# A graph convolution whose degree scaling, self loop and bias move to products on TensorE

## The edit

A diagonal matrix of the degrees is made for each graph on GpSimd, and the transpose of the adjacency becomes a product with it; a product of the identity with the same diagonal is added in the same bank for the self loop. ScalarE evicts the result. The bias enters the projection's bank by a product of a constant with two rows that hold its high and low parts (they are built once, on VectorE), and VectorE adds the relu to x straight from PSUM. ScalarE's scaling, GpSimd's addition of the bias and VectorE's addition of the identity are gone; the addition to x comes two steps earlier in the sweep.

```diff
@@ -90,6 +90,7 @@
         maskT = sb("maskT", [P, GRAPHS])
         W2T = sb("W2T", [P, P])
         b2row = sb("b2row", [P, P])
+        b2_rows = sb("b2_rows", [P, P], F32R)
         deg = sb("deg", [P, NG, GW])
         G = sb("G", [P, 2, HEADS * P], F32R)
         Wkq = sb("Wkq", [P, P])
@@ -170,8 +171,8 @@
 
         d_ld = [sem(f"d_adj_landed{i}") for i in range(2)]
         d_pow, d_dscale, d_T, d_adjT = sem("d_pow"), sem("d_scale"), sem("d_transposed"), sem("d_adjT")
-        d_HT, d_HTk, d_o, d_t, d_t1, d_x3 = (sem("d_HT"), sem("d_HT_kept"), sem("d_out"), sem("d_scaled"),
-                                             sem("d_biased"), sem("d_x3"))
+        d_HT, d_HTk, d_o, d_x3 = sem("d_HT"), sem("d_HT_kept"), sem("d_out"), sem("d_x3")
+        d_diag, p_b2 = sem("d_diagonal"), sem("prep_bias_rows")
 
         e_ld = [sem(f"e_adj_landed{i}") for i in range(2)]
         e_M, e_T, e_hi, e_lo = sem("e_mask_values"), sem("e_h_transposed"), sem("e_hT_high"), sem("e_hT_low")
@@ -242,6 +243,10 @@
 
         hd_s, HTd_s = work[6], work[5]
         adjTd_s = sT[:, 0:2 * ROWS].rearrange("p (b j e) -> p b j e", b=2, j=GW)
+
+        def diag_of(g):
+
+            return hT_all[:, g].rearrange("p (j e) -> p j e", e=P)
 
         def sm(h, k):
 
@@ -374,13 +379,14 @@
                 pool.wait_ge(c_sz, t + 1)
                 pool.tensor_tensor(diff[:, b], diff[:, b], gate_z[:, b], ALU.mult).then_inc(c_zd, 1)
 
-            def add_b2(g, b, _):
-
-                pool.wait_ge(d_t, g + 1)
-                t = hT_all[:, g].rearrange("p (j e) -> p j e", e=P)
-                pool.tensor_tensor(t, t, bcast(b2row[:, :]), ALU.add).then_inc(d_t1, 1)
-
-            sweep((STEPS, [(0, h_minus_n)]), (1, [(-4, add_b2), (2, ln_pow(D_PH))]), (3 / NG, [(2, ln_pow(E_PH))]))
+            def diagonal(g, b, _):
+
+                pool.wait_ge(c_T, NG * (STEPS - 1) + g + 1)
+                pool.wait_ge(d_pow, g + 1)
+                pool.tensor_tensor(diag_of(g), bcast(ident[:, :]), deg[:, g].unsqueeze(2).to_broadcast([P, GW, P]),
+                                   ALU.mult).then_inc(d_diag, 1)
+
+            sweep((STEPS, [(0, h_minus_n)]), (1, [(2, diagonal), (2, ln_pow(D_PH))]), (3 / NG, [(2, ln_pow(E_PH))]))
             pool.wait_ge(d_HT, NG)
 
             def shift(u):
@@ -524,6 +530,15 @@
                 dve.scalar_tensor_tensor(ce_rows[:, :], ce[:, :], ident[:, 1:2], ce_rows[:, :].bitcast(F32),
                                          ALU.mult, ALU.add).then_inc(p_ce, 1)
 
+                dve.tensor_copy(b2_rows[:, :], b2row[:, :]).then_inc(p_b2, 1)
+                dve.wait_ge(p_b2, 1)
+                dve.tensor_tensor(b2row[:, :], b2row[:, :], b2_rows[:, :].bitcast(F32), ALU.subtract).then_inc(p_b2, 1)
+                dve.wait_ge(p_b2, 2)
+                dve.tensor_scalar(b2_rows[:, :], b2_rows[:, :].bitcast(F32), ident[:, 0:1], None, ALU.mult).then_inc(p_b2, 1)
+                dve.wait_ge(p_b2, 3)
+                dve.scalar_tensor_tensor(b2_rows[:, :], b2row[:, :], ident[:, 1:2], b2_rows[:, :].bitcast(F32),
+                                         ALU.mult, ALU.add).then_inc(p_b2, 1)
+
                 for b in range(2):
                     last = dve.memset(Y_s[b][:, :, P + 1:P + 2], 1.0)
                 last.then_inc(a_ycol, 1)
@@ -614,17 +629,10 @@
                 last.then_inc(c_x2, 1)
 
 
-            def add_self(g, b, _):
-
-                dve.wait_ge(d_T, g + 1)
-                back(dve, d_HT, g - 1)
-                dve.tensor_tensor(adjTd_s[:, b], ps[:, 6 + b].rearrange("p (j e) -> p j e", e=P), bcast(ident[:, :]),
-                                  ALU.add).then_inc(d_adjT, 1)
-
             def relu_add(g, b, _):
 
-                dve.wait_ge(d_t1, g + 1)
-                dve.scalar_tensor_tensor(x_all[:, g], hT_all[:, g].rearrange("p (j e) -> p j e", e=P), 0.0, x_all[:, g],
+                dve.wait_ge(d_o, g + 1)
+                dve.scalar_tensor_tensor(x_all[:, g], ps[:, b].rearrange("p (j e) -> p j e", e=P), 0.0, x_all[:, g],
                                          ALU.max, ALU.add).then_inc(d_x3, 1)
 
             def constant_rows(g, b, _):
@@ -638,7 +646,7 @@
                                   along(ident[:, GW:2 * GW]), ALU.add).then_inc(e_c, 1)
 
             sweep((STEPS, [(1, split_h), (0, candidate), (-1, new_state), (1, low_g), (-3, to_x)]),
-                  (1, [(-3, constant_rows), (2, ln_stats(D_PH, lambda g, b: dve.wait_ge(c_x2, g + 1))), (-5, relu_add), (0, add_self),
+                  (1, [(-3, constant_rows), (2, ln_stats(D_PH, lambda g, b: dve.wait_ge(c_x2, g + 1))), (-3, relu_add),
                        (1, ln_shift(D_PH, True))]),
                   (3 / NG, [(2, ln_stats(E_PH, lambda g, b: dve.wait_ge(d_x3, g + 1))), (1, ln_shift(E_PH))]))
 
@@ -853,13 +861,11 @@
                 back(act, d_o, g - 1)
                 act.activation(flat(HTd_s[:, b]), ps[:, 2 + b], ACT.Copy).then_inc(d_HTk, 1)
 
-            def scale_o(g, b, _):
-
-                act.wait_ge(d_o, g + 1)
-                for j in range(GW):
-                    last = act.activation(hT_all[:, g, j * P:(j + 1) * P], ps[:, b, j * P:(j + 1) * P], ACT.Copy,
-                                          scale=deg[:, g, j:j + 1])
-                last.then_inc(d_t, 1)
+            def keep_adjT(g, b, _):
+
+                act.wait_ge(d_T, g + 1)
+                back(act, d_HT, g - 1)
+                act.activation(flat(adjTd_s[:, b]), ps[:, 6 + b], ACT.Copy).then_inc(d_adjT, 1)
 
             def apply_e(g, graphs):
                 t, b = g + NG * E_PH, g % 2
@@ -873,7 +879,7 @@
                     last.then_inc(ln_h, 1)
 
             sweep((STEPS, [(1, high_h), (-2, keep_nat), (0, reset), (-3, keep_g), (1, high_g), (0, candidate_and_update)]),
-                  (1, [(-2, keep_HT), (0, ln_apply(D_PH, hd_s, lambda t: back(act, d_HT, t - NG * D_PH - 1), True)), (-3, scale_o)]),
+                  (1, [(-2, keep_HT), (0, keep_adjT), (0, ln_apply(D_PH, hd_s, lambda t: back(act, d_HT, t - NG * D_PH - 1), True))]),
                   (3 / NG, [(0, lambda g, b, _: apply_e(g, range(GW)))]))
 
 
@@ -1108,8 +1114,11 @@
                 back(pe, d_adjT, g - 1)
                 if isinstance(g, int) and g == 0:
                     pe.wait_ge(c_gk, NG * (STEPS - 1))
-                for j in range(GW):
-                    last = pe.transpose(ps[:, 6 + b, j * P:(j + 1) * P], adj4[:, b, j], ident[:, :])
+                pe.wait_ge(d_diag, g + 1)
+                for j in range(GW):
+                    o = ps[:, 6 + b, j * P:(j + 1) * P]
+                    pe.matmul(o, adj4[:, b, j], diag_of(g)[:, j], start=True, stop=False)
+                    last = pe.matmul(o, ident[:, :], diag_of(g)[:, j], start=False, stop=True)
                 last.then_inc(d_T, 1)
 
             def d_agg(g, b, _):
@@ -1127,9 +1136,13 @@
             def d_project(g, b, _):
 
                 pe.wait_ge(d_HTk, g + 1)
-                back(pe, d_t, g - 1)
-                for j in range(GW):
-                    last = pe.matmul(ps[:, b, j * P:(j + 1) * P], HTd_s[:, b, j], W2T[:, :], start=True, stop=True)
+                back(pe, d_x3, g - 1)
+                if isinstance(g, int) and g == 0:
+                    pe.wait_ge(p_b2, 4)
+                pe.matmul(ps[:, b].rearrange("p (j e) -> p j e", e=P), ones2[:, :], bcast(b2_rows[:, :]),
+                          start=True, stop=False)
+                for j in range(GW):
+                    last = pe.matmul(ps[:, b, j * P:(j + 1) * P], HTd_s[:, b, j], W2T[:, :], start=False, stop=j == GW - 1)
                 last.then_inc(d_o, 1)
 
             sweep((STEPS, [(0, gate_products), (-2, c_agg), (-2, last_trans), (-1, step_trans)]),
@@ -1202,7 +1215,7 @@
             pe.wait_ge(p_ce, 4)
             pe.wait_ge(c_x2, NG)
             transpose_he(0)
-            pe.wait_ge(d_t, NG)
+            pe.wait_ge(d_x3, NG)
             pe.wait_ge(d_HTk, NG)
             pe.wait_ge(d_adjT, NG)
 
```

## The program it belongs to

```python
def _L2_gnn_ref(X, adj, W, b):
    adj_hat = adj + jnp.eye(N, dtype=adj.dtype)
    d = jnp.sum(adj_hat, axis=-1) ** (-0.5)
    adj_norm = d[..., :, None] * adj_hat * d[..., None, :]
    H = jnp.matmul(adj_norm, X)
    out = jnp.einsum('bnf,of->bno', H, W) + b
    return jax.nn.relu(out)
...
h = jnp.maximum(_layernorm(x, axis=-1), 0.0)
x = x + _L2_gnn_ref(h, adj, L2_gnn_W, L2_gnn_b)
```

## The kernel as it stood

| | |
|---|---|
| median of 3 runs | 999.85 us (998.98 to 999.87) |
| the profiled execution | 999.65 us, its span 997.8 us |
| mean granted clock of TensorE | 0.981 |
| PE busy | 904.1 us (91%) |
| ACT busy | 782.5 us (78%) |
| DVE busy | 749.1 us (75%) |
| POOL busy | 654.1 us (66%) |

### Its profile

The page is one execution under the profiler, slowest core; times in us unless marked ns, Lnnn a source line. Parts: engine busy times, 40 slices in busy tenths (PEclk is TensorE's granted clock), DMA queues, the critical chain, the costliest instruction groups (busy, mean ns, idle before and its releaser), DMA issues.

```text
span 997.8 us, 18638 instructions
## 1 busy us (share of the span) xinstructions
PE 904.1 (91%) x5433; PEld 768.0 (77%) x5433; DVE 749.1 (75%) x2717; ACT 782.5 (78%) x1581; POOL 654.1 (66%) x560
## 2 busy tenths in 40 slices
PE   4777689999999999999999878499999999999997
PEld 3667568888888888888888677377777788777896
DVE  4798866666666666666689999488888788888885
ACT  3799787777777777777766579499989898898996
POOL 2477535655555656565666657388878888888896
PEclk9999999999999999999999979799999999999999
DMA  7240000000000000000000022000000100000000
GB/s 201 69 131 25 1 1 1 1 1 1 1 1 1 2 1 1 1 1 1 1 1 22 22 68 82 14 14 25 26 26 25 46 26 25 25 25 26 26 25 22
DMA packets 48139, 25.36 MB, mean 25 GB/s; under 512 B 2852, under 2 KB 47607, under 8 KB 48039
## 3 DMA queue, kind: packets, MB, share of 16 engines
q1 hardware_dynamic: 46768, 23.44, 8.3%
q10 hardware_dynamic: 1078, 0.53, 0.2%
q0 software_dynamic: 192, 0.20, 0.1%
HBM read 18.92 MB, written 4.19 MB: 23 GB/s over the span
## 4 chain that ended last, share of the span: by engine, by line
PE 46%; POOL 24%; ACT 10%; DVE 9%; issue 9%; SPq 1%; DMA 1%; POOLq 0%; DVEq 0%; ACTq 0%
POOL edges L396 11%; PE ps L1047 11%; PE ps L1049 11%; PE ps L1048 11%; POOL gT_all L389 6%; PE ps L1100 6%; POOL edges L389 5%; ACT work L733 3%; PE ps L1079 3%; DVE bn L426 2%; ACT hT_all L860 1%; ACT work L779 1%; POOL work L403 1%; DMA hT_all<-in_L_gnn_fc_w 1%; PE ps L1169 1%
## 5 line engine op out<-in xcount | busy, mean ns | idle before, releaser
L371 POOL TENSOR_TENSOR work<-hT_all,work 128x512 f32<-128x512 f32 x80 | 120.6, 1508 | 181.4 <-ACT work L825 181.4
L1047 PE MATMUL ps<-split,gru_w 128*128 128x512 f32 x480 | 197.4, 411 | 1.4 <-DVE split L574 1.4
L1049 PE MATMUL ps<-split,gru_w 128*128 128x512 f32 x480 | 190.1, 396 | 0.0
L1048 PE MATMUL ps<-split,gru_w 128*128 128x512 f32 x480 | 190.0, 396 | 0.0
L1169 PE MATMUL ps<-hT_all,edges 128*128 128x128 f32 x1024 | 141.1, 281 | 11.4 <-ACT edges L895 11.3
L1169 PEld LDWEIGHTS ps<-hT_all,edges 128*128 128x128 f32 x1024 | 125.4, 191 | 22.7 <-ACT edges L895 20.2
L396 POOL TENSOR_TENSOR edges<-edges,small 128x512 f32<-128x512 f32 x128 | 134.4, 1050 | 10.8 <-DVE small L654 10.8
L375 POOL TENSOR_TENSOR work<-work 128x512 f32<-128x512 f32 x80 | 129.1, 1614 | 6.3
L597 DVE SCALAR_TENSOR_TENSOR work<-ps,gate_b,work 128x512 f32<-128x512 f32 x80 | 60.0, 751 | 78.7 <-ACT work L817 78.5
L349 POOL TENSOR_TENSOR rstd<-ve,half 128x4 f32<-128x4 f32 x64 | 66.4, 1038 | 78.7 <-DVE ve L436 59.9
L649 DVE TENSOR_REDUCE small<-edges 128x4 f32<-128x512 f32 x128 | 86.8, 678 | 41.3 <-ACT edges L889 41.0
(11 more groups left out here) (166 smaller groups left out, 2275.5 us busy)
## 6 DMA issues: line engine op xcount, KB each, us to landing
gT_all<-in_adj SPq DMA_DIRECT2D x32, 256.0 KB, 2.9
x_all<-in_x SPq DMA_DIRECT2D x16, 256.0 KB, 3.3
work<-in_adj SPq DMA_DIRECT2D x16, 256.0 KB, 2.8
out_x<-x_all SPq DMA_DIRECT2D x16, 256.0 KB, 2.6
gru_w<-split SPq DMA_DIRECT2D x64, 4.0 KB
gru_w<-gru_w SPq DMA_DIRECT2D x64, 4.0 KB
hT_all<-in_L_gnn_fp_w ACTq DMA_DIRECT2D x1, 512.0 KB, 8.2
hT_all<-in_L_gnn_fc_w SPq DMA_DIRECT2D x1, 512.0 KB, 8.3
```

The costliest lines, as they stand in the source:

```text
L371: pool.tensor_tensor(flat(diff[:, b]), hT_all[:, g], flat(cand_n[:, b]), ALU.subtract).then_inc(c_d, 1)
L1047: pe.matmul(ps[:, bank], hi, split[:, b, src], start=start, stop=False)
L1048: pe.matmul(ps[:, bank], lo, split[:, b, src], start=False, stop=False)
L1049: return pe.matmul(ps[:, bank], hi, split[:, b, src + 1], start=False, stop=stop)
```

## Expected

TensorE was to set the convolution's pace at 4.4 us a group. Keys and queries 6 us later, about 1 us for the bias split and up to 1 us at the GRU's end gave 999.85 + 7.5 = 1007.4 us, range 1002 to 1014.

## Timing with the edit

Slower: a run takes 0.56% more time than it did.

The changed kernel takes 1006.13 us (median of 6 runs, 1003.76 to 1007.38) against 999.86 us before (6 runs, 998.98 to 1002.39). The ratio is 1.0056 with an interval of 1.0038 to 1.0073: it is slower, by 3.8 to 7.3 us. The profiled execution took 1007.13 us, its span is 1004.2 us. It is among the longer of the six, and the one before (999.65 us) among the shorter, so the two traces lie 6.4 us apart (1004.2 - 997.8) where the ratio gives 5.6 us.

The account below looks back on a forecast made before the run.

Parts of the forecast that it names:

- The convolution's term: Graph convolution: with TensorE setting the pace, keys and queries start near 640.5, 6 us later than before.
- The pace of a group: Convolution, four graphs on TensorE: 2.5 - 0.4 + 2.1 + 0.23 = 4.4 us, against 3.02 us before.
- The start of the stage: Convolution's first groups, while VectorE finishes the GRU: part of TensorE's new work fills its idle time.
- the lighter steps: Groups at both ends of the convolution: cost TensorE less than the 12 full steps of 4.4 us; no size given.
- the third group's step: Early in the convolution: TensorE's step for the third group put at 575, with 12 full steps after it.
- The way to a faster kernel: Convolution: full TensorE clock, diagonal products nearer 0.7 us; stage 3 us early, 997 us; faster by over 0.2% given 0.07.
- The end of the stage: Last projection to keys and queries: one VectorE operation replaces scale, bias and relu, so about 2 us remain.
- The GRU's end: End of the GRU: making the diagonals on GpSimd delays it by up to 1 us.
- The setup: Start of the kernel: splitting the bias adds about 1 us.

## Looking back

### Why the prediction was right, and in which steps wrong

**Direction and size.** The prediction said 1007.4 us, slower, with 1002 to 1014 as the range; measured are 1006.13 us against 999.86, 5.6 us by the ratio where 7.5 were foreseen. The reason given was that TensorE, second to ScalarE before, inherits the work of three engines and sets the pace. That is the main cause of the outcome, and it is shown. In the changed kernel TensorE is busy 10.00 us of 10 in the middle of the convolution and its chain has no gap. With the bias product (0.23 us of a group) left out the kernel took 1002.66 us, 4.0 us less by the ratios. With the product for the self loop (0.89 us of a group) left out it took 995.61 us, by the ratios 10.7 us less than the changed kernel and 5.1 us less than the kernel before. With only the two products put into the kernel before (transpose and self loop) it took 1003.63 us, 3.1 us more by the ratio. So the self loop's product of the identity costs more than the whole loss: TensorE spends on it as much as on a real product, and it replaced an addition that VectorE had done before while it evicted. That kernel does less work than either, though, and a working one without the product is not found: with the addition given back to VectorE the kernel took 1008.72 us, as VectorE then set a pace of 3.86 us.

**The size was in part luck.** The prediction added 6 us in the convolution, 1 us in the setup and up to 1 us at the GRU's end. The traces have +2.8, +3.1 and -0.1 us, and +0.6 us in the last layer, for which there was no term. The convolution's term was twice too large, and the setup's too small in the trace.

**The pace of a group was mis-sized.** The prediction put a group at 4.4 us on TensorE: 1.06 us for each of the two new products, and 2.5 us for the work of before, read from TensorE's busy share. The trace of the changed kernel has 3.80 us. The 1.06 us is the time from the first issue to the end of the last of eight instructions; when the next group of products follows at once, its start comes 0.89 us after the last one's. The part between, 0.17 us, overlaps. The two new products are thus 1.8 us and not 2.1, and the work of before without its transposes, two products as well, 1.8 and not 2.1. That is 0.6 us too much a group and 7 us over twelve groups, which took 45.7 us. The Trainium skill, page "TensorE: Matmul & The Clock Gate", section "Step-by-step: what each phase is for", says the same, that the drain of one product overlaps the fill of the next; the trace agrees, with single instructions recorded at 0.27 us that follow each other every 0.11. What should have been read was the distance of neighbouring starts in the chain of waits, not the length of the group in the timeline or the busy share.

**The start of the stage and the lighter steps were mis-sized the other way.** The prediction put the third group's step at 575. In the changed kernel that group's products with the diagonals start at 578.9, which is 575.8 once the setup's 3.1 us are taken off; the first step that holds all four products comes at 581.6. The idle time there was not filled as counted on: TensorE stood still 2.18 us for the second group's diagonals, which GpSimd makes behind its last GRU step, and then ran at half speed from 575.0 to about 578.3. Pairs of instructions followed every 0.43 us, not every 0.22, with a granted clock of 0.83 over the ten microseconds. The kernel before waited and ran at the lower clock there too (0.55 between 570 and 580), so the first projection comes only 1.4 us later than before, counted from the GRU's last product. With the diagonals made earlier the kernel took 1006.68 us, no less: the GRU took 2.5 us longer and TensorE waited 2.05 us for VectorE instead. No gain was found at this place.

Set against the prediction's stage, with the setup's 3.1 us taken off, the third step came 0.8 us late, twelve groups took 7.1 us less, the lighter steps together 1.9 us more (12.6 against 10.7) and the end 1.2 us more. Keys and queries thus start 3.2 us earlier than foreseen (637.3 against 640.5). The errors cancelled in part. The way to a faster kernel that the prediction named asked for a full clock from 570 on and some 0.7 us a product; measured are 0.83 between 570 and 580, 1.00 from 580 to 640, and 0.89 us.

**The end of the stage.** Foreseen were about 2 us from the last projection's end to keys and queries instead of the long row of scale, bias and relu. The whole wait, from the last projection's start, fell from 7.4 to 4.2 us. The mechanism is right; from the projection's end it is 3.2 us, 1.2 us longer than said, as ScalarE evicts the transposed first group only at 638.92, when it has finished the normalizations of the last layer that stand ahead in its order (eight operations, 3.19 us from 635.83). With TensorE loaded by the two products alone and everything else as before, this wait was 6.8 us, so it is the shorter tail of the change that wins back some 3 us. The last three projections, which in the kernel before waited for ScalarE, win back another 2.5 us. The stage as a whole loses 71.3 - 68.5 = 2.8 us where the prediction had 6.

**The GRU's end** was to be delayed by up to 1 us, as GpSimd makes the first diagonals there. From the third to the last product of the GRU it is 427.9 us before and 427.8 after: nothing.

**The setup** was put at 1 us for splitting the bias. In the changed kernel's trace the four operations take 1.2 us, from 33.57 to 34.77 on VectorE, ahead of the memset that releases TensorE. But that trace is 3.1 us late at the GRU's start, and the cause of this is not settled. The split alone, added to the kernel before, cost 0.3 us by the ratio, between -1.0 and 1.6. Against that, in all six traces of kernels with the split the third GRU product starts between 140.6 and 141.7 us, and in the two without it at 138.2 and 137.3. Half-speed products in the setup do not explain it. Ten products (L978) last 5.32 us in the changed kernel and 3.46 before, with a granted clock between 20 and 40 us of 0.74 against 0.91; but with the bias product left out they last 3.46 us at 0.91, and the third GRU product starts latest of all, at 141.7. Taken from the ratio's 5.6 us, the stage's 2.8 and the last layer's 0.6 leave about 2 us for the setup, an estimate that the ratio's interval widens to 0.4 to 3.9.

### What to carry to other kernels

Moving work from three idle-looking engines to one product is a gain only as long as that engine stays behind the one that sets the pace: add the new load to its time per group before anything else (here 2.2 us of 3.02 by starts, 2.5 by the busy share), and count a diagonal or identity product as a full product. A constant that an eviction adds in passing is cheaper there as long as the evicting engine has room: VectorE did it inside a pace of 3.02 us before, and with the addition given back to it in the changed kernel it set 3.86 us itself. The price of pipelined products is the distance between their starts in a full stretch, and an estimate that uses a group's length is too dear each time, here by 0.17 us. The gain at the end of a stage, where operations of several engines follow one another, is separate from the pace: here it won back 3.2 us from the last projection on, where the slower pace cost 0.8 us a group.

### What the runs showed of the hardware

With the self loop's addition given back to VectorE, a VectorE operation of 0.16 us lasted 1.03 us, to the end of GpSimd's writing of the diagonals (604.74 to 605.78), when it was issued 0.04 us behind GpSimd's; VectorE's operation reads two operands from SBUF. With the self loop left out an operation with one SBUF operand (L442, otherwise 0.17 us) was held as well, to the end of the same GpSimd operation (602.16 and 602.18):

```profile
601.12 1.04 POOL L386 TENSOR_TENSOR hT_all<-ident,deg 128x512 f32<-128x512 f32 x1
...
601.92 0.26 DVE L442 TENSOR_SCALAR ve<-mv 128x4 f32<-128x4 f32 x1
```

In the changed kernel itself the normalization's statistics, which last 0.86 us, run through the same GpSimd operation without loss. The Trainium skill, page "SBUF — State Buffer", section "SBUF: two separate sides", has a lock on ports that GpSimd shares with those VectorE operations that have two SBUF inputs or run in a 2-port mode: whichever starts first holds it for its whole instruction. The first case agrees; the second, with one SBUF operand, agrees only if that operation runs in such a mode, which no trace here shows. In the kernel with the self loop's addition on VectorE this wait alone made 0.87 us of its 3.86 us a group. In the changed kernel the same GpSimd operation of 1.04 us mostly falls beside other VectorE work and the short operation takes 0.16 us, so here it is where the GpSimd operation starts that mattered, and not its length.
